# Mixer: decay products first, exponentials next, weight halves last; VectorE makes three low halves

## The edit

All four decay products are made before the first weighing, all exponentials before any weight half. Pieces 1 to 3 are no longer scaled in place by ScalarE, and piece 3 is made after the preparation of the first keys. Their low halves go from GpSimd to VectorE, in one operation that scales and subtracts, placed in the experts' stage after the gates are computed.

```diff
-    def make_hi(self, nc, act, p, part=0, parts=1):
+    def make_hi(self, nc, act, p, part=0, parts=1, scale=True):
...
-        nc.scalar.activation(self.k.w_hi[:, at + a:at + b], piece, ACT.Copy, scale=W_SCALE)
-        ins = nc.scalar.activation(piece, piece, ACT.Copy, scale=W_SCALE)
+        ins = nc.scalar.activation(self.k.w_hi[:, at + a:at + b], piece, ACT.Copy, scale=W_SCALE)
+        if scale:
+            ins = nc.scalar.activation(piece, piece, ACT.Copy, scale=W_SCALE)
...
+    def scale_lo(self, nc, dve, p):
+
+        _, _, n, at = self.pieces[p]
+        dve.wait_ge(self.s_hi, p + 1)
+        nc.vector.scalar_tensor_tensor(self.k.w_lo[:, at:at + n], self.k.ring[:, p % RING, 0:n], W_SCALE, self.k.w_hi[:, at:at + n],
+                                       ALU.mult, ALU.subtract).then_inc(self.s_lo, 1)
...
# mixer, TensorE
         turn(1, em)
-        log_decay(1)
+        for r in range(1, NH):
+            log_decay(r)
         pe.wait_ge(s_v, 1)
         for r in range(NH):
             weigh(r)
-            if r + 2 < NH:
-                log_decay(r + 2)
         prep.tensor(pe)
...
# mixer, ScalarE
-            if r:
-                L.make_hi(nc, act, r - 1)
-        L.make_hi(nc, act, NH - 1)
+        L.make_hi(nc, act, 0)
+        for p in (1, 2):
+            L.make_hi(nc, act, p, scale=False)
         act.wait_ge(L.s["consts"], 16)
         prep.scalar(act)
+        L.make_hi(nc, act, 3, scale=False)
...
# mixer, GpSimd
-        for p in range(2):
-            L.make_lo(nc, pool, p)
+        L.make_lo(nc, pool, 0)
...
# experts, GpSimd
-            if e in (0, 1, 3, 5):
-                L.make_lo(nc, pool, 2 + (e + 1) // 2)
+            if e in (3, 5):
+                L.make_lo(nc, pool, 4 + (e - 3) // 2)
...
# experts, VectorE
         f.weigh_vector(dve)
+        dve.wait_ge(L.s_lo, 1)
+        for p in range(1, RING):
+            L.scale_lo(nc, dve, p)
```

## What the kernel has to compute

```python
def _mlstm_head(q, k, v, ig, fg, eps=1e-06):
    log_f = jax.nn.log_sigmoid(fg)
    cs = concatenate([zeros((1, 1)), cumsum(log_f, axis=0)])
    log_d = where(tri(s), (cs - cs.T)[1:, 1:] + ig.T, neg)
    m = max(log_d, axis=-1, keepdims=True)
    d = exp(log_d - m)
    c = q @ (k.T / sqrt(dh)) * d
    n = maximum(sum(c, axis=-1, keepdims=True), exp(-m))
    return c / (n + eps) @ v

def _moe(x, ...):                       # 8 experts, 128 -> 512 -> 128, top 2
    h = gelu(einsum('nd,edf->enf', x_flat, w1) + b1)
    out = einsum('enf,efd->end', h, w2) + b2
    normed = layernorm(x_flat + out) * gamma + beta
    y = einsum('end,ne->nd', normed, gates)
```

## Baseline

| what | value |
|---|---|
| time, median of 3 (lowest to highest) | 300.86 us (290.91 to 304.36) |
| the profiled execution, time and span | 290.92 us, 289.1 us |
| spans of the 8 cores | 284.2 to 289.1 us |
| TensorE / VectorE / ScalarE / GpSimd busy | 83% / 59% / 48% / 20% |
| mean granted TensorE clock, core 2 | 0.929 |
| L170, GpSimd, a low half of 128x1024 (three forms together) | 23 times, 1555 ns mean |
| L837, VectorE, scalar_tensor_tensor of 128x512 f32 (two forms together) | 23 times, 679 ns mean |
| L160 and L161, ScalarE, high half and scaling | 29 times each, 19.9 and 19.8 us |

### One profiled run, no edit

One profiled execution on the slowest core, in us unless ns is written; L12 is line 12 of the kernel. 1 busy time (PEld: TensorE's weight loads), 2 busy tenths in 40 slices (PEclk: granted clock), 3 DMA queues, 4 the chain that ended last, 5 costly groups with the idle time before them and its releaser, 6 DMA issues.

```text
span 289.1 us, 4668 instructions; the slowest of 8 cores (284.2 to 289.1 us)
## 1 busy us (share of the span) xinstructions
PE 240.2 (83%) x1726; PEld 166.8 (58%) x1726; DVE 171.0 (59%) x508; ACT 140.0 (48%) x264; POOL 59.2 (20%) x67
## 2 busy tenths in 40 slices
PE   6889879986768879999996688778687797689966
PEld 2478569982334458999884345445344594344455
DVE  3624737998896365655555893356943344793582
ACT  2478298860435446759513356143463540556230
POOL 6024409762060000555602000000000000000000
PEclk9965999997989999999999599996999799999989
DMA  5999302699140000482000000000000000000000
GB/s 139 266 350 297 106 17 74 191 297 345 62 137 9 2 0 2 147 299 85 1 0 2 0 0 0 2 0 18 3 0 16 24 2 0 0 0 2 1 3 18
DMA packets 7104, 21.09 MB, mean 73 GB/s; under 512 B 1188, under 2 KB 3620, under 8 KB 6440
## 3 DMA queue, kind: packets, MB, share of 16 engines
q1 hardware_dynamic: 7080, 20.78, 23.0%
HBM read 19.99 MB, written 0.13 MB: 70 GB/s over the span
## 4 chain that ended last, share of the span: by engine, by line
PE 44%; DVE 27%; issue 15%; ACT 7%; POOL 3%; DMA 1%; SPq 0%; POOLq 0%; DVEq 0%; ACTq 0%
PE ps L765 10%; PE ps L504 10%; DVE small L1319 6%; PE ps L1182 3%; PE ps L1142 3%; PE ps L1168 3%; PE ps L548 2%; PE ps L740 2%; POOL rstd L93 1%; DMA ctx<-in_ctx 1%; PE ps L113 1%; ACT P L1281 1%; DVE small L625 1%; PE ps L269 1%; DVE xn L85 1%
## 5 line engine op out<-in xcount | busy, mean ns | idle before, releaser
L1319 DVE TENSOR_REDUCE small<-ps 128x2 f32<-128x512 f32 x64 | 41.3, 686 | 6.5 <-PE ps L1142 6.3
L170 POOL TENSOR_TENSOR w_lo<-ring,w_hi 128x1024 f16<-128x1024 f32 (+2 forms) x23 | 35.4, 1555 | 44.4 <-ACT ring L161 37.6
L1281 ACT ACTIVATE P<-ps 128x1024 f32<-128x1024 f32 x32 | 31.5, 1022 | 21.7 <-PE ps L1168 21.7
L504 PE MATMUL ps<-x_hi,w_hi 128*128 128x256 f16 x129 | 35.5, 275 | 3.2 <-ACT P L582 1.7
L1142 PE MATMUL ps<-KZ,Qs 128*128 128x256 f16 x128 | 25.3, 299 | 12.9 <-DVE small L1319 7.6
L93 POOL TENSOR_TENSOR rstd<-rstd,minus_half 128x2 f32<-128x2 f32 x8 | 5.6, 699 | 147.3 <-DVE rstd L82 147.2
L504 PE MATMUL ps<-x_lo,w_hi 128*128 128x256 f16 x129 | 35.4, 275 | 0.0
L504 PE MATMUL ps<-x_hi,w_lo 128*128 128x256 f16 x129 | 35.4, 275 | 0.0
L101 PE MATMUL ps<-NM 128*128 128x512 f16 x113 | 31.1, 415 | 4.6 <-DVE small L630 3.5
L765 PE MATMUL ps<-w_down,PH 128*128 128x128 f32 x224 | 31.4, 288 | 0.6 <-DVE PH L857 0.4
L765 PEld LDWEIGHTS ps<-w_down,PH 128*128 128x128 f32 x224 | 28.9, 202 | 2.2 <-DVE PH L857 1.2
(11 more groups left out here) (263 smaller groups left out, 394.4 us busy)
## 6 DMA issues: line engine op xcount, KB each, us to landing
ring<-in_l1f_up SPq DMA_DIRECT2D x9, 512.0 KB, 5.0
w_down<-in_l1f_dn SPq DMA_DIRECT2D x1, 2304.0 KB, 18.2
ring<-in_l0f_up SPq DMA_DIRECT2D x4, 512.0 KB, 10.6
w_down<-in_l0f_dn SPq DMA_DIRECT2D x1, 2048.0 KB, 21.1
l0f_aux<-in_l0f_aux SPq DMA_DIRECT2D x1, 1108.0 KB, 14.7
gating<-in_gating SPq DMA_DIRECT2D x1, 1056.0 KB, 9.4
w_down<-in_l2f_dn SPq DMA_DIRECT2D x1, 1024.0 KB, 7.9
ring<-in_l2f_up SPq DMA_DIRECT2D x2, 512.0 KB, 6.4
```

What stands on the lines that cost most here:

```text
L170: ins = nc.gpsimd.tensor_tensor(self.k.w_lo[:, at + a:at + b], self.k.ring[:, p % RING, a:b], self.k.w_hi[:, at + a:at + b], ALU.subtract)
L504: ins = nc.tensor.matmul(out, w[:, at:at + P], x[:, :], start=(n == 0), stop=(n == 2))
L1281: nc.scalar.activation(k.P32[:, u % 4, :], s, ACT.Exp, scale=self.scale).then_inc(self.s_ex, 1)
L1319: nc.vector.tensor_reduce(self.mx[:, g % 2, :, j], k.ps[:, j % 2, :].rearrange("p (t n) -> p t n", t=T), X_AXIS, ALU.max).then_inc(self.s_ ...
```

## Forecast, written ahead of the run

TensorE was taken to bound the mixer's heads, ending 1.6 to 2 us earlier; later key transfers and pieces leave some 1 us of that, so 290.9 - 1 = 289.9 us, predicted as 290 us, range 286 to 302 us.

## Measured

Change in run time: +3.9%.

The changed kernel takes 302.78 us (median of 4, 301.74 to 305.04) beside 295.88 us for the kernel before (median of 4, 290.8 to 304.36): ratio 1.0392, 95% interval 1.0315 to 1.0469. The ratio goes by 290.91 and 290.8 us beside 302.77 and 301.74 us, and leaves out the executions of before above 300 us, whose clocks were not recorded. With four executions of four above 300 us beside two of four, this chip alone can't tell the change from chance. Later measurements on other chips gave 1.0115 and 1.0415 for the same two kernels.

The account below looks back on a forecast made before the run.

Parts of the forecast that it names:

- The sum: Whole kernel: 290.9 - 1 = 289.9 us, with later stages carrying the remaining gain through; 0.89 for a time within 2%.
- the gain of 1 us: From expert 4's down products on: of 2 us gained in the mixer, some 1 us is left and carried through.
- priced at nothing: VectorE's three low halves, between the gates and first residual where it sat idle 4.7 us, were to cost nothing.
- priced at 1 us: DMA queue and expert 4: later key transfers and pieces leave some 1 us of the 2 us gain.
- VectorE's operations: Between the gates and the first residual: three low halves of some 1.1 to 1.4 us each, an estimate.
- The wait for piece 6: Expert 4: key transfers last from 36 to 46 us, pieces 6 and 7 land at about 50.5 us, ScalarE waits about 2.5 us.
- case for slower: Piece 6 lands at 54 us, TensorE idles over 3 us in expert 4, clock halves: about 295 us; over 2% slower 0.05.
- The mixer's gain: Mixer, bounded by TensorE: the heads should end 1.6 to 2 us earlier.
- TensorE's one wait: Mixer: TensorE's wait for head 0's decay and product, about 0.8 us, is filled by products 2 and 3.
- a decay product made at full clock: Mixer: about one of products 2 and 3 falls into the stretch still at full clock, saving another 0.8 us.
- The spread of the times before: Whole kernel: three times before between 290.91 and 304.36 us, from which the range 286 to 302 us was set.

## Looking back

### Why the prediction was wrong

The forecast was 290 us, within 2% of before, with a range to 302 us. The change measured 302.78 us, 3.9% slower by a ratio that leaves out two of the four executions of the kernel before, at 300.86 and 304.36 us. So what the change does is read from the later measurements on other chips.

- **Main cause, and the step that failed: the granted clock.** The sum took every stage behind the mixer at the clock of the profile before and carried the gain of 1 us through. Instead TensorE was held at 0.81 of 2.4 GHz from about 41 to about 200 us on the slowest core, but for short falls to half. On a third chip all six executions of the changed kernel had such cores, 21 of 24 pairs, against 3 of 44 for the kernel before, and the medians were 302.84 and 291.19 us. The difference, 11.65 us, is what the level costs either kernel: there the cores of the changed kernel with a mean clock of 0.85 span 11.6 us more than its others, and those of the kernel before 11.8 us more. On a second chip no pair of either kernel had the level for long, and the loss was 3.0 us.
- **Which part brings it on: the low halves, not the mixer's order.** This was measured on a fourth chip. With the mixer's order alone the kernel took 290.29 us beside 291.33 us, one pair of 36 at the low level. With the low halves alone it took 303.46 us beside the same, 9 of 24 pairs at the low level, in five of six executions. On that chip the kernel before had none in 52. The part of the change whose work was priced at nothing, since VectorE was idle there, and whose later loads were priced at 1 us, holds the loss.
- **What in the low halves does it stays open.** The gap in expert 4, where TensorE waits for piece 6, isn't needed for it: with the key transfers put behind pieces 6 and 7 that gap is gone, and 19 of 32 pairs still had the level. Neither is the burst: with VectorE's three low halves set apart, at 35.8, 42.3 and 45.6 us, it was 15 of 32. VectorE's operations themselves, the later key transfers, and ScalarE's and GpSimd's lighter load were not tried singly.
- **The wait for piece 6 was seen but taken too small.** The prediction said that the queue of 16 key transfers would go from 36 to 46 us, which it did (36.25 to 46.35 us), that the piece would land at 50.5 us and ScalarE wait 2.5 us. The piece was issued at 46.39 us and landed near 52.5 us, 6.2 us later, with piece 7 and four more loads issued right behind it; before it took 4.6 us. ScalarE waited 3.94 us. On a core of the second chip it waited 5.17 us, TensorE stood still from 50 to 54 us and was granted 0.50 until 58 us. The prediction had this fall of the clock in its case for slower, only for a wait over 3 us, and gave that case about 295 us; on the second chip the whole change took 293.93 us beside 290.95 us (ratio 1.0115). With the keys behind the pieces it took 289.7 us there, 1.2 us under the kernel before, and the interval of that ratio (0.993 to 1.0002) just takes in no change. So the wait was worth 4.2 us there, where the forecast lost 1 us to it.
- **The mixer's gain was right in size, and in part by luck.** The heads were forecast to end 1.6 to 2 us earlier, 0.8 us from TensorE's one wait and 0.8 us from a decay product made at full clock. From first decay product to last weighing they took 9.7 us for 11.6 us, 1.8 us less. The wait of 0.8 us is filled. No further product was made at full clock, as the clock fell to 0.50 at about 15 us instead of 16.5 us; the products of heads 2 and 3 took 1.28 us each instead of 1.58 us at the same half clock, and the weighings gave the rest. With the mixer's order alone the whole kernel gained 0.2 us on one chip and 1.0 us on another.
- **VectorE's operations were right in time.** They were forecast at 1.1 to 1.4 us each and took 1.22 us, 3.50 us together, and VectorE then still waited 1.1 us for the first down products.
- **The spread of the times before was read as noise.** The range went to 302 us because the three times before lay between 290.91 and 304.36 us, as if that would strike both kernels alike. In the executions with recorded clocks on the third and fourth chips the upper times are those with a pair of cores at 0.85, and on the third chip the change moved all six executions there. That the cores stand near a limit which a small change makes them cross is a reading that fits this, and is not shown: the limit itself was not measured.

### What to carry to other kernels

When the times of one program fall into two groups some 4% apart and the cores of the upper group show a lower mean clock, the lower clock is a term of its own: ask of a change whether it makes that group more frequent, and judge by the count of cores at either level, on more than one chip, not by one profile. Work that looks free because its engine is idle can still shift when a ring slot is released, and with it everything that stands behind that load in an in-order queue; put large loads with an early use in front of small ones with a late use. The time from issue to landing is a term too: for the same 512 KB it was 4.6 us in one place of the queue and 6.2 us in another. A fix for such a wait should be measured apart from the change that made it: here the reorder of the queue was worth 4.2 us on one chip and 2.4 us on another.

### What the runs showed of the hardware

- Besides 1.00 and 0.50 there is a granted clock of 0.81, and it comes and goes in pairs of cores, not in dies: in all executions with recorded clocks the two cores 2n and 2n + 1 had the same level, and in one execution cores 2 to 5 had 0.843 to 0.847 while cores 0, 1, 6 and 7 had 0.930 to 0.941.
- It differs by chip. On the second chip the profiled cores had it only in short spells, nearly all between 42 and 80 us, the kernel with the mixer's order alone (on all eight cores) as well as the changed one (292.8 to 296 us in the six executions of the latter). On the third chip the changed kernel had it from about 41 us on in most pairs (301.5 to 304.4 us). The kernel before was profiled on the first chip only, where it had no such spell.
- A wait at 0.81 was followed by 0.50 in one case and not in others. In the profile of the changed kernel on the first chip, six cores at 0.81 saw ScalarE wait 2.36 to 4.22 us for piece 6 and stayed at 0.81, while the two at 1.00 saw it wait 3.65 and 5.74 us and fell to 0.50. On the second chip core 0 was at 0.81, waited 4.29 us, and fell as well:

```profile
50.00:52.00 2.00, 2.00 (x16) 1.59 (x14) 1.41 (x4) 0.00 (x0) 0.63 (x1) 0.81 0.65 219
54.00:56.00 2.00, 1.70 (x9) 1.40 (x10) 0.48 (x1) 2.00 (x7) 2.00 (x2) 0.51 1.06 319
```

- On the third chip the keys behind the pieces brought 1.1 us in the mean span of the cores at 0.85 (298.3 to 297.2 us) and 1.3 us in that of the others (286.7 to 285.4 us).
